# Two embedding sums moved between the gathers, and one folded weight product moved around the first scores

### What is the reference?

```python
V, S, D, H = (8000, 256, 192, 768)
y = emb[x]                                             # 8 sequences of 256 rows
y = y + pos_encoding(y.shape[1], y.shape[2], y.dtype)
q = y @ Wq + bq
k = y @ Wk + bk
v = y @ Wv + bv
attn = jax.nn.softmax(jnp.einsum('bsh,bth->bst', q, k), axis=-1)
a = jnp.einsum('bst,bth->bsh', attn, v) @ Wo + bo
y = layernorm2d(y + a, ln1_w, ln1_b)
f = jax.nn.gelu((y @ W1 + b1) @ W2 + b2, approximate=False)
y = layernorm2d(y + f, ln2_w, ln2_b)
...
h = h + _L0_attn_ref(_layernorm(h, axis=-1), L0_attn_W_qkv, L0_attn_W_proj)
h = h + _L0_ffn_ref(_layernorm(h, axis=-1), L0_ffn_w_router, ...)
```

### What does the change do?

- The first six gathers (sequences 0 to 2) are issued, then comes the sum of sequence 0, the two gathers of sequence 3, the sum of sequence 1, and the other eight gathers. Each of the first two sequences has a semaphore of its own for its rows.
- The first product (`Aw`) is made in bank 5 in place of bank 0. The step of sequence 0 is written out: transposes and queries come right after the first product, the first half of the second product (`VO`) after the queries, its second half after the scores, and the values last.
- On ScalarE the copy of `VO` stands behind the softmax of sequence 0; on VectorE the maximum of sequence 0 stands ahead of the copy of its values.

```diff
-        rows_first, rows_in = sem("rows_first"), sem("rows_in")
+        rows_first, rows_in = [sem("rows_first0"), sem("rows_first1")], sem("rows_in")
...
-        def pipeline(eng, step, stages=3, late=None):
+        def pipeline(eng, step, stages=3, late=None, opening=None):
             def peeled(i):
+                if i == 0 and opening:
+                    opening()
+                    return
                 if late and i in late:
                     late[i]()
...
         def _(pool):
             pool.wait_ge(ld_idx, 16)
-            for t in range(SEQS * HALVES):
+            def gather(t, landed):
                 pool.indirect_dma_start(X[:, t, :], None, d["emb"],
-                                        bass.IndirectOffsetOnAxis(ap=idx[:, t:t + 1], axis=0)).then_inc(rows_first if t < 2 * HALVES else rows_in, 16)
+                                        bass.IndirectOffsetOnAxis(ap=idx[:, t:t + 1], axis=0)).then_inc(landed, 16)
+            def embed(n, s):
+                nc.gpsimd.tensor_tensor(ys[s][:, :, 0:DIM], tiles(X, n), pos[:], ALU.add).then_inc(a_y.sem, 1)
+
+            for t in range(2 * HALVES):
+                gather(t, rows_first[t // HALVES])
+            for t in range(2 * HALVES, 3 * HALVES):
+                gather(t, rows_in)
             pool.wait_ge(dve_consts, 7)
+            pool.wait_ge(ld_pos, 16)
+            for n in range(2):
+                pool.wait_ge(rows_first[n], 16 * HALVES)
+                embed(n, n)
+                if n == 0:
+                    for t in range(3 * HALVES, 4 * HALVES):
+                        gather(t, rows_in)
+            for t in range(4 * HALVES, SEQS * HALVES):
+                gather(t, rows_in)
-            pool.wait_ge(ld_pos, 16)
-            pool.wait_ge(rows_first, 16 * 2 * HALVES)
...
             def tok_step(new, heads, norm1, mlp, norm2):
-                if new:
+                if new and not (isinstance(new[0], int) and new[0] < 2):
...
-            folded(0, Aw, 0, DIM + 1)
-            folded(1, VO, 2, DIM)
+            folded(0, Aw, 5, DIM + 1)
...
+            def tok_first():                              # ScalarE
+                tok_step((0, 0), None, None, None, None)
+                folded(1, VO, 2, DIM)
...
+            def tok_first():                              # VectorE
+                tok_max(0, 0)
+                tok_values(0, 0)
...
-            fold_weights(0, 0, None, DIM + 1)
-            pe.wait_ge(ld_fold, 64)
-            fold_weights(2, 2, 0, DIM)
-            pe.wait_ge(fold_set, 2)
+            fold_weights(5, 0, None, DIM + 1)
             pe.wait_ge(ld_const, 32)
             pe.wait_ge(dve_consts, 13)
             pe.wait_ge(slots_set, 9)
...
+            def tok_first():                              # TensorE
+                tok_front1(0, 0)
+                pe.wait_ge(fold_set, 1)
+                tok_queries(0, 0)
+                pe.wait_ge(ld_fold, 64)
+                fold_weights(2, 2, 0, DIM, (0,))
+                tok_scores(0, 0)
+                fold_weights(2, 2, 0, DIM, (1,))
+                pe.wait_ge(fold_set, 2)
+                tok_values(0, 0)
```

More of the change, by code:

```diff
@@ L242, in build @@
         pre_ffn = sem("pre_ffn")
-        out_dma = sem("out_dma")
         a_y, a_yT, a_yTs = sig("a_y"), sig("a_yT"), sig("a_yTs")
@@ L474, in tok_step @@
                     pool.wait_ge(a_res.sem, a_res.freed(n))
-                    nc.gpsimd.tensor_tensor(ys[s][:, :, 0:DIM], tiles(X, n), pos[:], ALU.add).then_inc(a_y.sem, 1)
+                    embed(n, s)
                 if norm1:
@@ L647, in tok_step @@
                                              bias=nm[s][:, h:h + 1], accum_out=rs[s][:, h:h + 1]).then_inc(a_exp.sem, 1)
-            tok_end = pipeline(act, tok_step, 5, late={2: high_halves, 3: lambda: folded(2, W12, 7, DIM)})
+            def tok_first():
+                tok_step((0, 0), None, None, None, None)
+                folded(1, VO, 2, DIM)
+            tok_end = pipeline(act, tok_step, 5, opening=tok_first, late={2: high_halves, 3: lambda: folded(2, W12, 7, DIM)})
             act.wait_ge(slots_set, 9)
@@ L857, in row_stats, with tok_values, tok_max @@
                 nc.vector.tensor_scalar(RV[:, :, 1], RV[:, :, 1], eps, None, ALU.add).then_inc(ve.sem, 1)
+            def tok_values(n, s):
+                dve.wait_ge(a_vp.sem, a_vp.done(n))
+                dve.wait_ge(a_o.sem, a_o.freed(n))
+                nc.vector.tensor_copy(vp[s][:].rearrange("p a b -> p (a b)"), bank(4 * s + 2)[:, 0:2 * DIM]).then_inc(a_vps.sem, 1)
+            def tok_max(n, s):
+                dve.wait_ge(a_sc.sem, a_sc.done(n))
+                dve.wait_ge(a_exp.sem, a_exp.freed(n))
+                nc.vector.tensor_reduce(nm[s][:], bank(4 * s).rearrange("p (h t) -> p h t", h=HALVES), AX.X, ALU.max,
+                                        negate=True).then_inc(a_max.sem, 1)
             def tok_step(new, heads, norm1, mlp, norm2):
@@ L894, in tok_step @@
                 if new:
[L895 to L898, removed]
+                    tok_values(*new)
                 if norm2:
@@ L913, in tok_step @@
                 if new:
[L914 to L920, removed]
+                    tok_max(*new)
+            def tok_first():
+                tok_max(0, 0)
+                tok_values(0, 0)
+            tok_end = pipeline(dve, tok_step, 5, opening=tok_first, late={3: low_halves})
             def low_half(src, s, h, first, slot):
@@ L1262, in first_products @@
                     front_product(B_, 0, 0, *W_B, m)
-            pipeline(pe, tok_step, 4, late={1: lambda: fold_weights(7, 3, 1, DIM, (0,)), 2: lambda: fold_weights(7, 3, 1, DIM, (1,)),
+            pipeline(pe, tok_step, 4, opening=tok_first, late={1: lambda: fold_weights(7, 3, 1, DIM, (0,)), 2: lambda: fold_weights(7, 3, 1, DIM, (1,)),
                                             3: lambda: pe.wait_ge(fold_set, 3),
```

### Where does the old version spend its time?

How to read it: one execution, slowest core, us unless ns; L and a number is a source line. 1 busy time by engine, 2 the same in 40 slices (tenths; PEclk the granted TensorE clock), 3 DMA queues, 4 the chain that set the end, 5 groups by cost and what they waited for, 6 DMA issues and landing times.

```text
span 531.0 us, 11193 instructions
## 1 busy us (share of the span) xinstructions
PE 423.6 (80%) x4112; PEld 315.1 (59%) x4120; DVE 332.9 (63%) x743; ACT 266.4 (50%) x404; POOL 223.8 (42%) x345
## 2 busy tenths in 40 slices
PE   0788898886556899999997823497999999999895
PEld 0666786875434556765575513264586775867664
DVE  4003578787665687878878766878875574654601
ACT  0012345554154356645664642174947749477580
POOL 3711134455745255456643563404245153421423
PEclk9979899896678999999999655788999999999988
DMA  4910200000000110110014001101101011010001
GB/s 165 355 38 14 107 0 1 0 1 20 20 1 2 21 22 1 22 20 20 0 21 157 1 2 20 21 1 22 21 1 36 1 36 26 9 35 16 2 16 31
DMA packets 23581, 17.33 MB, mean 33 GB/s; under 512 B 18322, under 2 KB 22516, under 8 KB 22900
## 3 DMA queue, kind: packets, MB, share of 16 engines
q1 hardware_dynamic: 22772, 15.22, 10.5%
q0 software_dynamic: 768, 1.57, 0.9%
HBM read 11.02 MB, written 1.57 MB: 24 GB/s over the span
## 4 chain that ended last, share of the span: by engine, by line
PE 57%; DVE 16%; issue 9%; ACT 9%; POOL 5%; DMA 2%; POOLq 0%; ACTq 0%; DVEq 0%; SPq 0%
PE PS L1122 45%; PE PS L1274 6%; ACT PT L680 4%; DVE QS L960 4%; PE PS L1155 4%; POOL X L439 2%; PE PS L1349 2%; DVE QT L951 2%; DVE QS L925 1%; ACT QS L659 1%; DMA X<-in_emb,idx 1%; DVE ON L974 1%; DVE bs L824 1%; DVE top L1007 1%; POOL PT L490 1%
## 5 line engine op out<-in xcount | busy, mean ns | idle before, releaser
L960 DVE TENSOR_REDUCE QS<-PS 128x4 f16<-128x1024 f32 (+2 forms) x88 | 100.0, 1178 | 42.2 <-PE PS L1122 41.1
L680 ACT ACTIVATE PT<-PS 128x1024 f32<-128x1024 f32 (+1 forms) x88 | 84.3, 995 | 35.3 <-PE PS L1122 35.3
L1122 PE MATMUL PS<-QT 64*128 64x256 f16 (+1 forms) x768 | 63.9, 265 | 13.6 <-ACT PT L680 6.5
L587 POOL TENSOR_TENSOR fold<-H,fold 128x512 f16<-128x512 f32 x24 | 27.2, 1164 | 86.1 <-ACT H L780 86.1
L1122 PEld LDWEIGHTS PS<-QT 64*128 64x128 f16 x768 | 24.6, 95 | 51.1 <-issue 23.3
L1122 PE MATMUL PS<-PT,VA 128*32 128x256 f32 (+1 forms) x768 | 50.4, 372 | 3.5 <-POOL PT L513 2.1
L1274 PE MATMUL PS<-ident,QS 128*128 128x128 f16 x576 | 39.4, 225 | 14.7 <-DVE QS L925 10.6
L1274 PEld LDWEIGHTS PS<-ident,QS 128*128 128x128 f16 x576 | 35.0, 101 | 19.0 <-ACT QS L659 9.8
L447 POOL TENSOR_TENSOR rstd<-rv,half_neg 128x2 f32<-128x2 f32 x24 | 16.8, 701 | 64.8 <-DVE rv L857 64.2
L597 ACT COPY OT<-PS 96x512 f32<-96x512 f32 x16 | 9.3, 581 | 60.6 <-PE PS L1155 60.6
L513 POOL TENSOR_SCALAR_AFFINE_SELECT PT<-PT 128x1536 f32<-128x1536 f32 x16 | 24.8, 1550 | 29.1 <-ACT PT L680 28.6
(11 more groups left out here) (166 smaller groups left out, 924.9 us busy)
## 6 DMA issues: line engine op xcount, KB each, us to landing
fold<-in_fold_l SPq DMA_DIRECT2D x2, 1158.0 KB, 5.6
PT<-in_w SPq DMA_DIRECT2D x1, 2016.0 KB, 7.8
fold<-in_w SPq DMA_DIRECT2D x1, 1536.0 KB, 6.3
out<-h SPq DMA_DIRECT2D x8, 192.0 KB, 2.1
fold<-in_fold_r SPq DMA_DIRECT2D x1, 1152.0 KB
PT<-in_wqkv SPq DMA_DIRECT2D x1, 576.0 KB, 15.2
xT<-XS SPq DMA_TRANSPOSE x32, 2.5
X<-in_emb,idx POOLq DMA_INDIRECT x16, 6.5
```

Of the source, the lines that this page charges most:

```text
L587: nc.gpsimd.tensor_tensor(hidl[s][:, ks], hidf[:, ks], hidh[s][:, ks], ALU.subtract).then_inc(S["hl"].sem, 1)
L680: nc.scalar.activation(dst, pair_view(6 - 2 * (k % 2), nh // 2, w), ACT.Exp, scale=SCALE).then_inc(S["exp"].sem, 1)
L960: nc.vector.tensor_reduce(dst, pair_view(2 * (k % 2), nh // 2, w), AX.X, ALU.max, negate=True).then_inc(S["max"].sem, 1)
L1122: return nc.tensor.matmul(out, l, r, start=start, stop=stop, skip_group_check=free)
```

### How long did it take before?

| | |
|---|---|
| median of 3 runs | 533.88 us (532.3 to 534.47) |
| profiled execution | 532.78 us |
| span of its profile | 531.0 us |
| mean granted clock of TensorE | 0.907 |
| busy: PE, PEld, DVE, ACT, POOL | 80%, 59%, 63%, 50%, 42% |
| chain that ended last, by engine | PE 57%, DVE 16%, issue 9%, ACT 9%, POOL 5%, DMA 2% |

### Did it help?

The kernel now needs 1.6% less time.

| | before | after |
|---|---|---|
| median | 534.17 us (532.3 to 534.77, 4 runs) | 525.58 us (523.11 to 526.96, 4 runs) |
| ratio | | 0.9841 (95% interval 0.9806 to 0.9875) |
| profiled execution | 532.78 us | 526.96 us |
| span of its profile | 531.0 us | 525.2 us |
| mean granted clock of TensorE | 0.907 | 0.906 |

The changed kernel takes 8.6 us less in the medians and 5.8 us less in the two profiled executions; the interval of the ratio corresponds to 6.7 to 10.4 us. Every ratio here leaves out slow executions, those more than 1.5% above the fastest of the same kernel.

What follows compares the result with a forecast made beforehand. Before the second sequence TensorE was taken to idle for the first embedding sum, behind all sixteen gathers. Gains of 4.5 us (idle time) and 1 us (clock), passed on nearly whole: 533.9 less 5.4 is 528.5 us, range 525.5 to 532.0.

Steps and rivals of the forecast that it cites:

- The first sum would be made at 16 to 17 us, and the transposes would follow the first product: Before the second sequence: GpSimd makes the first embedding sum near 16 to 17 us; transposes follow the first product at 17.95.
- The second product's load would cost little, since it lands inside the queries: First sequence on TensorE: the load that the second product waits for lands inside the queries and should cost little.
- The copy of the second product would be exposed for 0.6 us: First sequence: the values now wait for the second product's copy, estimated at 0.6 us.
- The idle time removed would bring 4.5 us: TensorE before the second sequence: without the idle time this sequence begins at 35.7 us instead of 40.2, 4.5 us earlier.
- The clock would give back 1 us of 3: First sequence's queries and values: with the idle time gone, about half the clock loss returns, 1 us rather than 3.
- The advance would pass to the end nearly whole: Behind 40 us engines wait for data, not a fixed time; 4.5 and 1 us reach the end nearly whole.
- The way to a slower kernel: Start: short gaps lower the clock earlier; second product 10.6 us instead of 5.3, second sequence some 3 more; about 537.5 us.

### Why was the prediction right, and where a term was too small?

The main cause of the measured outcome: TensorE begins the second sequence at 33.3 us instead of 40.1, because it no longer stands idle ahead of the first sequence and because its clock no longer falls there; this advance of 6.8 us passes to the end as far as the runs can tell. The changed kernel took 525.6 us against 534.2. With 6.76 us of unused matmuls put ahead of the second sequence it took 533.2 us, 1.002 of the kernel before (0.9986 to 1.0055).

The forecast was 528.5 us, 5.4 less than before; measured were 525.58 us, 8.6 less, 0.1 us above the lower end of the range. The mechanism was right, but that the number fell inside the range owes something to luck: the idle time was put 0.8 us too high, the clock 2 us too low, and 1.8 us of the measured difference come from neither.

- **The first sum would be made at 16 to 17 us, and the transposes would follow the first product.** Right. GpSimd made the sum from 15.53 to 16.52 us, after 0.9 us of waiting for its rows, and the transposes followed the first product, which in this execution ended near 18.8 us.
- **The second product's load would cost little, since it lands inside the queries.** Right: TensorE's wait of 2.8 us for it is gone, and from 20.06 to 28.84 us its matmuls stand without a wait.
- **The copy of the second product would be exposed for 0.6 us.** Right: 0.57 us.
- **The idle time removed would bring 4.5 us.** Right in kind, and 3.7 us in size. The prediction's sum took 28.23 us, the end of the embedding sum, for the beginning of the transposes, which is 28.37; that is worth 0.1 us. The waits that went make 2.8 + 2.4 = 5.2 us, and the new one takes 0.6. Another 0.4 us went because the load of the first product came later in this execution (12.62 against 12.21 us), and 0.5 because that product took 6.24 against 5.71 us; neither is of the change's making, as far as these runs show: over all eight profiled executions that product began between 12.21 and 13.06 us and took 5.71 to 7.18 us, and 5.71 also in the changed kernel with 20 unused matmuls behind it.
- **The clock would give back 1 us of 3.** This term was the mis-sized one: the clock gave back all 3.0. The 38 chained matmul records of queries, values, scores and half of the third product took 10.47 us in the kernel before. In the changed one queries, second product, scores, values and the same half took 8.78 + 4.02 = 12.80 us; less 5.3 for the second product that is 7.5. The run that isolates it is the kernel before with 2.2 us of unused matmuls in its second idle stretch: the clock stayed at 1.00, the same 38 records took 7.46 us, and the kernel took 530.8 us, a ratio of 0.9958 (0.9927 to 0.9988). The prediction halved the term on no row of its own; the gaps of the new order, 0.8 and 0.6 us, did not bring the clock down. That the clock falls ahead of the first sequence is read from one execution of the kernel before, and that it doesn't from one execution each of six: the changed kernel, its two forms with unused matmuls behind the first sequence, and three forms of the kernel before in which the second idle stretch is filled or shrinks to 0.6 us.
- **The advance would pass to the end nearly whole.** Right, by the run above with 533.2 us. The gathers ended at 29.8 us instead of 27.1, 2.7 us later where 3 to 4 were expected, and nobody waited for the last: the third sequence's sum, which needs the rows of all six later sequences, waited until 40.9 us for VectorE to release its tile:

```profile
40.88 1.00 POOL L446 TENSOR_TENSOR PT<-X,pos 128x384 f32<-128x384 f32 x1 [11.07 <-DVE PT L937]
```

- **The way to a slower kernel** was that short gaps bring the clock down earlier. It did not come about: 1.00 from 12 to 53 us. Its terms, 533.9 - 4.5 + 5.3 + 3, make 537.7 us and not 537.5.

The terms add up to 5.2 - 0.6 - 0.4 - 0.5 + 3.0 = 6.7 us, against 6.8 read. Undoing either part tells what each is worth. With the early sums alone, TensorE's order as before, the kernel took 528.0 us (ratio 0.9951, 0.9905 to 0.9996), and the second sequence began 4.8 us earlier, counted from the first product's beginning; for the whole change it is 7.2 by the same count. So the early sums bring most of it, the clock's 3.0 us among it, and the new order the other 2.4 us, the wait for the load. With TensorE's new order alone it took 539.0 us (1.0147, 1.0054 to 1.024): the idle time became one of 8.07 us, the clock behind it was 0.57, and the second sequence began 6.4 us later. The order pays only once the sum is early.

The 8.6 us of the medians are 1.8 more than the advance. That difference isn't explained, and need not be one: each median is of four executions, the median of the kernel before was 0.6 and 1.2 us lower in two later sets of 23 executions, the interval of the ratio reaches down to 6.7 us, and behind the second sequence's start the two profiled executions take 490.8 us before and 491.8 after.

The Trainium skill, in "TensorE: Matmul & The Clock Gate", section "What's actually happening", says that the half clock is the array's default and that activity releases it. The traces agree as far as they go: 0.57 behind two idle stretches of 2.8 and 2.4 us, and 1.00 when the second of them was filled or shrank to 0.6 us. By itself the first stretch, 2.4 to 2.8 us, brought nothing down at once. What the second one does alone was not tried. The length of an idle stretch does not settle it: later in the first layer one of 1.9 us brought the clock down in one execution and not in another, as the last section shows.

The Trainium skill, in "DMA: Bandwidth & Descriptors", section "Why a DMA increments its semaphore by 16 and not by 1", says that of transfers sharing a semaphore a later one's increments can fill the count of an earlier one. The change gives each of the first two sequences a semaphore of its own, and each sum waits for that one's full count; no run here waited for a part of a shared count.

### What carries over to other kernels?

When an engine issues many transfers and then does the first piece of work that another engine waits for, put this piece behind the transfers that it needs, and the rest of the issuing after it. When the critical engine has two pieces of idle time and a block of work that isn't wanted yet, let the block wait behind the work that is; but only once that work's input is there, or the new order makes the idle time longer. Price a stretch of TensorE work that ends idle time at both clocks: here the clock gave 3.0 of 6.8 us, and a few unused matmuls in the gap are a cheap way to measure that share, once it is known how long one takes.

### What did the runs show of the hardware that was not expected?

- Extra work made the kernel faster: with 2.2 us of unused matmuls in an idle stretch the kernel took 2.2 us less (0.6 to 3.9). In the trace the clock of the next stretch is 1.00 in place of 0.57, the first sequence's transposes begin 0.2 us later and the second's 2.8 us earlier.
- Each float32 matmul of 192 columns has two records in the trace, and one matmul cost 0.33 to 0.37 us (12.63 us for 38, 4.16 us for 12, 2.20 us for 6), twice what a count of records as matmuls suggests. Two of the runs with unused matmuls were sized wrongly by this.
- The part behind the second sequence's start took between 489.8 and 496.1 us in eight profiled executions of kernels that are alike there. Its work doesn't differ, but the clocks do. In the 25 us that begin 22 us behind that start the granted clock was 1.00 in the changed kernel, with 132 matmul records, and 0.84 in the kernel with the early sums alone, with 117. The two part behind one and the same wait of 1.9 us for ScalarE. Here the idle stretch and the one behind it, the changed kernel's first:

```profile
53.60:55.55 1.95, 0.03 (x2) 0.01 (x1) 1.92 (x5) 1.39 (x5) 0.00 (x0) 1.00 0.00 0
55.55:59.00 3.45, 3.45 (x20) 3.07 (x21) 1.12 (x4) 2.36 (x3) 1.43 (x2) 1.00 0.03 5
```

```profile
56.40:58.32 1.92, 0.01 (x2) 0.00 (x1) 1.89 (x5) 1.39 (x5) 0.00 (x0) 0.90 0.00 0
58.32:61.84 3.52, 3.52 (x12) 3.49 (x13) 0.80 (x3) 1.87 (x2) 1.43 (x2) 0.50 0.02 5
```

Why the clock fell in the one and not in the other, no run shows. The ten executions of the kernel with the early sums alone lie in two groups: seven took 526.8 to 528.8 us at a mean clock of 0.911 to 0.921, three 532.8 to 533.9 us at 0.897 to 0.901. So a gain of 2 to 3 us in such a kernel is read from the stage in the trace and confirmed over many executions; one execution's total does not show it.
